# An autoencoder's last store, moved from one queue to two others and dealt out differently

## The chip, the core and the metric

The kernel runs on 1 core of one Trainium2 chip. The metric is the device time of one execution in microseconds (us). The core has the engines PE (TensorE), DVE (VectorE), ACT (ScalarE), POOL (GpSimd) and SP (SyncE), and 16 DMA engines that carry what the instruction queues of SP, ACT and POOL give them.

## The reference

```python
def reference(r_x, L0_rec_w, L0_rec_b):     # x: 1024 x 10202, w: 10202 x 32, b: 32
    h = jax.nn.sigmoid(x @ w + b)           # 1024 x 32
    y_pred = jax.nn.sigmoid(h @ w.T)        # 1024 x 10202
    return y_pred
```

Everything is float32. A row of x or y has 10202 numbers, 40,808 bytes. The kernel must read 41.8 MB of x and write 41.8 MB of y.

## The kernel before, in words

The 1024 rows are cut into 8 tiles (TILES) of 128 rows, one row per partition. The columns are cut into 5 chunks of 2048 (CHUNK); the last one overlaps its neighbour so that it is full. For each tile PE turns x chunk by chunk (line 348, through work_ps), DVE copies the turned blocks to SBUF (line 273), and PE multiplies them with w (line 355). Line 363 adds up four partial sums and line 230 makes h from them on ACT. Then PE makes the logits of each chunk (line 374) and ACT puts them through the sigmoid into y_sb (line 217, two instructions per chunk, each of which raises probs_ready by one).

Loads and stores go in two moves per tile (MOVES): columns 0 to 6143 (24,576 bytes per row, 3072 KB in all) and columns 6144 to 10201 (4058 columns, 16,232 bytes per row, 2029 KB). SP's queue issues the loads of x (lines 143, 161 and 139), two tiles ahead. ACT's queue issues all 16 stores, in `store` (lines 192 to 198), each as soon as probs_ready says that its chunks are done. The very last one is called for by line 263, behind the last sigmoid. At the end of the program SP waits for the four semaphores `stored` (lines 165 and 166), each of which counts one move of the even or of the odd tiles.

POOL builds two constants (ident and same_d) and clears bias_rows at the start, and has nothing to do after that.

Two decode steps of the last tile use work_ps beside logit_ps, since the encoder no longer needs it.

Of the kernel before, what the change touches and what calls it, by code (L numbers as in the profile page):

```python
# [5 lines left out]
def rec_autoencoder(nc: bass.Bass, x: bass.AP, w: bass.AP, b: bass.AP, y: bass.AP):  # L6
# [15 lines left out]
    ROWS, V = x.shape  # L22
    D = w.shape[1]
    P = 128
    G = P // D
    TILES = ROWS // P
# [10 lines left out]
    EVACS = 2  # L37
# [2 lines left out]
    MOVES = [0, 3]  # L40
    SECOND = [slice(0, 1), slice(1, 3), slice(3, 5)]
    W_FIRST = 2
    LATE = 1
    assert D == 32 and BLOCKS % (ROUND * CHUNK_ROUNDS) == 0 and TILES % 2 == 0 and TILES >= 4
    assert CHUNKS == 5
# [9 lines left out]
    def move_cols(k):  # L55

        return slice(MOVES[k] * CHUNK, V if k + 1 == len(MOVES) else MOVES[k + 1] * CHUNK)
# [6 lines left out]
    with ctx:  # L64
        def sb(name, shape, dt=f32):
            return ctx.enter_context(nc.sbuf_tensor(name, shape, dt))
# [4 lines left out]
        def sem(name):  # L71
            return ctx.enter_context(nc.semaphore(name))
# [5 lines left out]
        turned = sb("turned", [P, TURNED, ROUND * P])  # L78
        quarters = sb("quarters", [P, P])
        h_sb = sb("h_sb", [P, 2, P])  # L80
        bias_rows = sb("bias_rows", [P, D])
        bias = sb("bias", [P, D])
        warm = sb("warm", [1, 1])
# [30 lines left out]
        h_ready = sem("h_ready")  # L114
        logits_ready = sem("logits_ready")
        probs_ready = sem("probs_ready")
        stored = [sem(f"stored{i}") for i in range(2 * len(MOVES))]

        w_part = w_sb[:, 0:CHUNKS - 1, :, :].rearrange("p c m d -> p c (m d)")
# [15 lines left out]
        @block.sync  # L135
        def _(sp):
            def load(t, parity, k):
                cols = move_cols(k)
                sp.dma_start(x_sb[:, parity, cols], x_tiles[t, :, cols]).then_inc(x_loaded[parity * len(MOVES) + k], 16)

            def load_first(c):
                cols = slice(c * CHUNK, min(V, (c + 1) * CHUNK))
                sp.dma_start(x_sb[:, 0, cols], x_tiles[0, :, cols]).then_inc(x_first[c], 16)  # L143

            def tile_step(t, parity):
                for k in range(len(MOVES)):
                    sp.wait_ge(round_turned, ROUNDS * t + move_stop(k) * CHUNK_ROUNDS)
                    load(t + 2, parity, k)

            load_first(0)  # L150
            load_first(1)
            sp.dma_start(w_part[:, 0:W_FIRST, :], w_rows[:, 0:W_FIRST, :]).then_inc(w_loaded, 16)  # L152
            load_first(2)
            sp.dma_start(w_part[:, W_FIRST:, :], w_rows[:, W_FIRST:, :]).then_inc(w_more_loaded, 16)  # L154
            sp.dma_start(w_sb[:, CHUNKS - 1, :, :].rearrange("p m d -> p (m d)"), w_end_rows  # L155
                         ).then_inc(w_end_loaded, 16)
            load_first(3)
            load_first(4)
            for k, chunks in enumerate(SECOND):
                cols = slice(chunks.start * CHUNK, min(V, chunks.stop * CHUNK))  # L160
                sp.dma_start(x_sb[:, 1, cols], x_tiles[1, :, cols]).then_inc(x_second[k], 16)
            with sp.Fori(0, (TILES - 2) // 2) as i:
                for e in range(2):
                    tile_step(2 * i + e, e)
            for each in stored:
                sp.wait_ge(each, 16 * TILES // 2)

        @block.gpsimd
        def _(pool):
            steps = [0]  # L170

            def step(ins):
                steps[0] += 1
                ins.then_inc(pool_step, 1)
                pool.wait_ge(pool_step, steps[0])

            step(nc.gpsimd.memset(ident[:, :], 0.0))
            nc.gpsimd.affine_select(out=ident[:, :], in_=ident[:, :], compare_op=ALU.not_equal, fill=1.0,  # L178
                                    base=0, pattern=[[-1, P]], channel_multiplier=1).then_inc(ident_ready, 1)
            nc.gpsimd.memset(bias_rows[:, :], 0.0).then_inc(bias_zeroed, 1)  # L180
            step(nc.gpsimd.memset(same_d[:, :], 0.0))
            for g in range(G):
                v = same_d[:, :].rearrange("p (g d) -> p g d", d=D)
                ins = nc.gpsimd.affine_select(out=v, in_=v, compare_op=ALU.not_equal, fill=1.0,  # L184
                                              base=-g * D, pattern=[[0, G], [-1, D]], channel_multiplier=1)
                if g < G - 1:
                    step(ins)
            ins.then_inc(consts_ready, 1)

        @block.scalar  # L190
        def _(act):
            def store(t, parity, c):

                for k in range(len(MOVES)):
                    if c + 1 == move_stop(k):
                        act.wait_ge(probs_ready, EVACS * (CHUNKS * t + c + 1))
                        act.dma_start(y_tiles[t, :, move_cols(k)], y_sb[:, parity, move_cols(k)]  # L197
                                      ).then_inc(stored[parity * len(MOVES) + k], 16)

            def copy_round(r):  # L200

                act.wait_ge(round_turned, r + 1)
                if r >= TURNED:
                    act.wait_ge(round_summed, r + 1 - TURNED)
                nc.scalar.copy(turned[:, r % TURNED, :], turn_ps[r % TURN_BANKS][:, :]).then_inc(round_copied_act, 1)  # L205

            def probs(t, parity, c, uses, logits=logit_ps):
                if uses is not None and c in MOVES:
                    act.wait_ge(stored[parity * len(MOVES) + MOVES.index(c)], 16 * uses)
                act.wait_ge(logits_ready, CHUNKS * t + c + 1)  # L210
                cols = y_sb[:, parity, chunk_cols(c)].rearrange("p (g v) -> p g v", v=BANK)
                per = G // EVACS

                for n, e in enumerate((1, 0) if c == CHUNKS - 1 else (0, 1)):
                    if n and c == CHUNKS - 1:
                        act.wait_ge(probs_ready, EVACS * (CHUNKS * t + c))
                    nc.scalar.activation(cols[:, e * per:(e + 1) * per, :],  # L217
                                         logits[:, e * per * BANK:(e + 1) * per * BANK].rearrange(
                                             "p (g v) -> p g v", v=BANK),
                                         ACT.Sigmoid).then_inc(probs_ready, 1)  # L220
                    if n == 0 and (uses is not None or c or parity):

                        if c:
                            store(t, parity, c - 1)
                        else:
                            store(t - 1, 1 - parity, CHUNKS - 1)

            def hidden(t, parity):
                act.wait_ge(sum_ready, t + 1)
                nc.scalar.activation(h_sb[:, parity, :], sum_ps[:, P:2 * P], ACT.Sigmoid,  # L230
                                     bias=bias[:, 0:1]).then_inc(h_ready, 1)

            def tile_step(t, parity, late_uses, uses):
                hidden(t - 1, 1 - parity)
                for c in range(CHUNKS):
                    if c < LATE:
                        probs(t - 2, parity, CHUNKS - LATE + c, late_uses)
                    else:
                        probs(t - 1, 1 - parity, c - LATE, uses)


            act.wait_ge(bias_zeroed, 1)
            act.dma_start(bias_rows[0:P:D, :], bass.AP(tensor=b.tensor, offset=b.offset, ap=[[0, G], [1, D]])
                          ).then_inc(bias_loaded, 16)
            act.wait_ge(ident_ready, 1)
            nc.scalar.activation(warm[0:1, 0:1], ident[0:1, 0:1], ACT.Sigmoid)  # L246
            for r in range(1, ROUNDS, 2):
                copy_round(r)
            act.wait_ge(bias_ready, 1)
            hidden(0, 0)  # L250
            for c in range(CHUNKS - LATE):
                probs(0, 0, c, None)
            tile_step(2, 0, None, None)
            tile_step(3, 1, None, 1)
            with act.Fori(0, (TILES - 4) // 2) as i:
                tile_step(2 * i + 4, 0, i + 1, i + 1)
                tile_step(2 * i + 5, 1, i + 1, i + 2)
            last = (TILES - 1) % 2
            hidden(TILES - 1, last)
            probs(TILES - 2, 1 - last, CHUNKS - 1, TILES // 2 - 1)  # L260
            for c in range(CHUNKS):
                probs(TILES - 1, last, c, TILES // 2 - 1, logit_ps if c % 2 else work_ps)
            store(TILES - 1, last, CHUNKS - 1)

        @block.vector
        def _(dve):
# [185 lines left out]
```

## Time and profile before

| what | value |
|---|---|
| median of 3 runs | 209.25 us (209.18 to 209.36) |
| the profiled execution's own time | 209.14 us |
| its span, from the first to the last instruction | 207.3 us |
| outside the span | 1.8 us |
| PE busy | 178.2 us (86%) |
| DVE busy | 101.2 us (49%) |
| ACT busy | 86.5 us (42%) |
| POOL busy | 2.1 us (1%) |
| moved by DMA | 85.06 MB, mean 410 GB/s |

The busy shares are averages over the whole span. The share of the DMA engines stands apart, by 40 slices of the span, and is read as the mean over 16 engines: a share of 1.00 means that all 16 were moving packets, and one engine alone is 1/16, or 0.06. A packet here is one row of a transfer, or a 4-byte mark that an engine writes behind its part of a transfer and that raises the transfer's semaphore; such marks count under "under 512 B".

### The profile page before, as it was taken

Reading aid. Unit: us, or ns where it says so; the run is one execution under the profiler, and the core shown is the slowest. Engines: PE = TensorE matmul, PEld = TensorE weight load, DVE = VectorE, ACT = ScalarE, POOL = GpSimd, SP = SyncE. Lnnn points to the kernel's source line nnn. Section 1 sums busy time; section 2 is a strip of 40 time slices with the busy share of each in tenths; the row PEclk is TensorE's granted clock in tenths of the full one; section 3 lists DMA queues with packets and bytes.
Section 4 is the critical chain, followed back from the end, with each engine's and each line's share of the span. In section 5 each row is a group of like instructions: output and inputs, shape, how many; then the busy total and the mean of one; then the engine's idle time right before and its main releaser. Section 6 shows DMA issues by size and latency. Waiting matters only on the chain.

```text
span 207.3 us, 5479 instructions
## 1 busy us (share of the span) xinstructions
PE 178.2 (86%) x2272; PEld 130.2 (63%) x2272; DVE 101.2 (49%) x166; ACT 86.5 (42%) x100; POOL 2.1 (1%) x12
## 2 busy tenths in 40 slices
PE   7885989999999999999999999999999999662000
PEld 6865777766777677776677767777677776310000
DVE  0461966655566545665466654666446664000000
ACT  2331303333653345534454434544354533698000
POOL 4000000000000000000000000000000000000000
PEclk9996999999999999999999999999999999999555
DMA  6999999999999999999999999999999999999990
GB/s 223 425 409 434 423 425 447 411 439 404 435 418 435 428 425 420 427 411 442 431 423 436 417 428 436 425 432 431 422 433 423 439 441 406 424 405 451 412 385 25
DMA packets 5893, 85.06 MB, mean 410 GB/s; under 512 B 633, under 2 KB 633, under 8 KB 1401
## 3 DMA queue, kind: packets, MB, share of 16 engines
q1 hardware_dynamic: 3568, 43.10, 49.5%
q10 hardware_dynamic: 2312, 41.79, 47.3%
q8 instruction: 9, 0.15, 0.3%
q14 instruction: 4, 0.02, 0.0%
HBM read 43.10 MB, written 41.79 MB: 409 GB/s over the span
## 4 chain that ended last, share of the span: by engine, by line
PE 77%; DMA 7%; ACT 5%; SPq 1%; issue 1%; DVE 0%; ACTq 0%; DVEq 0%
PE work_ps L348 39%; PE logit_ps L374 18%; PE work_ps L355 18%; DMA x_sb<-in_r_x_dram 7%; ACT y_sb L217 5%; PE work_ps L363 2%; SPq L143 1%; SPq L155 0%; SPq L154 0%; SPq L152 0%; ACTq L197 0%; ACT h_sb L230 0%; DVE w_sb L307 0%; DVE quarters L279 0%; DVE w_sb L308 0%
## 5 line engine op out<-in xcount | busy, mean ns | idle before, releaser
L273 DVE COPY turned<-work_ps 128x512 f32<-128x512 f32 x150 | 93.8, 683 | 73.5 <-PE work_ps L348 73.3
L348 PEld LDWEIGHTS work_ps<-ident,x_sb 128*128 128x128 f32 x640 | 80.1, 196 | 30.0 <-issue 20.7
L217 ACT ACTIVATE y_sb<-logit_ps 128x1024 f32<-128x1024 f32 x74 | 71.8, 1025 | 63.4 <-PE logit_ps L374 61.2
L348 PE MATMUL work_ps<-ident,x_sb 128*128 128x128 f32 x640 | 90.5, 292 | 4.4 <-DMA x_sb<-in_r_x_dram 3.6
L374 PE MATMUL logit_ps<-w_cols,h_sb 32*128 32x512 f32 x296 | 42.2, 640 | 2.3 <-ACT y_sb L217 2.3
L355 PE MATMUL work_ps<-turned,w_sb 128*32 128x128 f32 x1280 | 43.2, 276 | 0.0
L355 PEld LDWEIGHTS work_ps<-turned,w_sb 128*32 128x32 f32 x1280 | 32.5, 109 | 5.5 <-issue 0.8
L374 PEld LDWEIGHTS logit_ps<-w_cols,h_sb 32*128 32x128 f32 x296 | 11.6, 183 | 11.0 <-issue 6.7
L230 ACT ACTIVATE h_sb<-work_ps,bias 128x128 f32<-128x128 f32 x8 | 2.9, 368 | 23.5 <-PE work_ps L363 23.5
L205 ACT COPY turned<-work_ps 128x512 f32<-128x512 f32 x10 | 5.9, 586 | 15.1 <-PE work_ps L348 15.1
L363 PEld LDWEIGHTS work_ps<-quarters,same_d 128*128 128x128 f32 x16 | 2.4, 188 | 6.0 <-DVE quarters L279 5.2
L217 ACT ACTIVATE y_sb<-work_ps 128x1024 f32<-128x1024 f32 x6 | 6.0, 1094 | 0.0
L374 PE MATMUL work_ps<-w_cols,h_sb 32*128 32x512 f32 x24 | 3.4, 638 | 1.9 <-ACT y_sb L217 1.4
L396 PE MATMUL work_ps<-ident 128*128 128x128 f32 x16 | 3.7, 424 | 1.5 <-POOL ident L178 1.5
L284 DVE STREAM_TRANSPOSE w_cols<-w_sb 128x512 f32<-128x512 f32 x5 | 4.9, 1029 | 0.0
L363 PE MATMUL work_ps<-quarters,same_d 128*128 128x128 f32 x16 | 3.9, 326 | 0.4 <-DVE quarters L279 0.4
L396 PEld LDWEIGHTS work_ps<-ident 128*128 128x128 f32 x16 | 3.3, 226 | 1.5 <-POOL ident L178 1.5
L279 DVE COPY quarters<-work_ps 128x128 f32<-128x128 f32 x8 | 2.3, 292 | 2.8 <-PE work_ps L355 2.1
L374 PEld LDWEIGHTS work_ps<-w_cols,h_sb 32*128 32x128 f32 x24 | 1.0, 183 | 3.7 <-ACT y_sb L217 3.0
L246 ACT ACT_TABLE_LOAD x1 | 1.3, 1283 | 2.7 <-issue 2.7
L184 POOL TENSOR_SCALAR_AFFINE_SELECT same_d<-same_d 128x128 f32<-128x128 f32 x4 | 1.2, 308 | 0.6
L307 DVE MEMSET w_sb<- 2x320 f32 x1 | 0.3, 325 | 0.1
(11 smaller groups left out, 1.8 us busy)
## 6 DMA issues: line engine op xcount, KB each, us to landing
out_dram<-y_sb ACTq DMA_DIRECT2D x8, 3072.0 KB, 21.4
x_sb<-in_r_x_dram SPq DMA_DIRECT2D x6, 3072.0 KB, 23.8
out_dram<-y_sb ACTq DMA_DIRECT2D x8, 2029.0 KB, 22.3
x_sb<-in_r_x_dram SPq DMA_DIRECT2D x7, 2029.0 KB, 25.5
x_sb<-in_r_x_dram SPq DMA_DIRECT2D x5, 1024.0 KB, 9.9
x_sb<-in_r_x_dram SPq DMA_DIRECT2D x1, 2048.0 KB, 22.2
w_sb<-in_L_rec_w_dram SPq DMA_DIRECT2D x2, 512.0 KB, 9.2
x_sb<-in_r_x_dram SPq DMA_DIRECT2D x1, 1005.0 KB, 15.8
```

What stands on the lines that cost most here:

```text
L143: sp.dma_start(x_sb[:, 0, cols], x_tiles[0, :, cols]).then_inc(x_first[c], 16)
L205: nc.scalar.copy(turned[:, r % TURNED, :], turn_ps[r % TURN_BANKS][:, :]).then_inc(round_copied_act, 1)
L217: nc.scalar.activation(cols[:, e * per:(e + 1) * per, :], logits[:, e * per * BANK:(e + 1) * per * BANK].rearrange("p (g v) -> p g v", v=B ...
L230: nc.scalar.activation(h_sb[:, parity, :], sum_ps[:, P:2 * P], ACT.Sigmoid, bias=bias[:, 0:1]).then_inc(h_ready, 1)
L273: nc.vector.tensor_copy(turned[:, slot, :], bank[:, :]).then_inc(round_copied, 1)
L279: nc.vector.tensor_copy(quarters[:, :], sum_ps[:, 0:P]).then_inc(quarters_copied, 1)
L284: nc.vector.transpose(w_cols[:, c, :].rearrange("k (i m) -> k m i", i=D), w_sb[:, c, :, :]).then_inc(w_cols_ready, 1)
L348: ins = nc.tensor.transpose(bank[:, j * P:(j + 1) * P], blocks[:, m, :], ident[:, :])
L355: ins = nc.tensor.matmul(sum_ps[j * D:(j + 1) * D, 0:P], w_sb[:, c, r % CHUNK_ROUNDS * ROUND + j, :], turned[:, (parity * ROUNDS + r) % TU ...
L363: nc.tensor.matmul(sum_ps[:, P:2 * P], same_d[:, :], quarters[:, :], start=True, stop=True).then_inc(sum_ready, 1)
L374: ins = nc.tensor.matmul(logits[:, g * BANK:(g + 1) * BANK], h_sb[at, parity, :], w_cols[at, c, :], start=True, stop=True)
L396: nc.tensor.transpose(turn_ps[0][:, 0:P], ident[:, :], ident[:, :])
```

## The change

The last store, that of tile 7's second move (128 rows of 4058 columns), is taken from ACT's queue. Rows 0 to 125 are stored by one transfer from POOL's queue, with max_dma_last_dim at 8116 bytes, so that each row goes in two pieces of 2029 columns. Rows 126 and 127 are stored by a transfer from SP's queue. Both wait for probs_ready to reach its last value. POOL's queue also gets two small transfers, from x in DRAM into a spare tensor: one of 7 rows of 2 times 8 bytes ahead of the store, right behind the constants, and one of 11 such rows behind the store. The store's size in pieces and the numbers 7, 126 and 11 are bound together by the asserts in the diff. SP waits for four more semaphores at the end, and for one increment less of the old one.

```diff
+    AHEAD, WIDE_ROWS, BEHIND = 7, 126, 11
+    HALF = (V - MOVES[1] * CHUNK) // 2
+    assert 2 * HALF == V - MOVES[1] * CHUNK and WIDE_ROWS % 14 == 0 and (AHEAD + 14 + BEHIND) % 16 == 0
...
+        spare = sb("spare", [P, 16])
...
+            end = (TILES - 1) % 2 * len(MOVES) + len(MOVES) - 1
+            rest = slice(WIDE_ROWS, P)
+            sp.wait_ge(probs_ready, EVACS * CHUNKS * TILES)
+            sp.dma_start(y_tiles[TILES - 1, rest, move_cols(1)], y_sb[rest, (TILES - 1) % 2, move_cols(1)]
+                         ).then_inc(rest_stored, 16)
             for each in stored:
-                sp.wait_ge(each, 16 * TILES // 2)
+                sp.wait_ge(each, 16 * (TILES // 2 - (each is stored[end])))
+            sp.wait_ge(rest_stored, 16)
+            sp.wait_ge(wide_stored, 16)
+            sp.wait_ge(moved_ahead, 16)
+            sp.wait_ge(moved_behind, 16)
...
+            def move_few(rows, col):
+
+                return nc.gpsimd.dma_start(spare[0:rows, col:col + 8].rearrange("p (a b) -> p a b", b=4)[:, :, 0:2],
+                                           x_tiles[0, 0:rows, 0:8].rearrange("p (a b) -> p a b", b=4)[:, :, 0:2])
...
             ins.then_inc(consts_ready, 1)
+
+
+            move_few(AHEAD, 0).then_inc(moved_ahead, 16)
+            pool.wait_ge(probs_ready, EVACS * CHUNKS * TILES)
+            wide = slice(0, WIDE_ROWS)
+            nc.gpsimd.dma_start(y_tiles[TILES - 1, wide, move_cols(1)], y_sb[wide, (TILES - 1) % 2, move_cols(1)],
+                                max_dma_last_dim=4 * HALF).then_inc(wide_stored, 16)
+            move_few(BEHIND, 8).then_inc(moved_behind, 16)
...
                 probs(TILES - 1, last, c, TILES // 2 - 1, logit_ps if c % 2 else work_ps)
-            store(TILES - 1, last, CHUNKS - 1)
```

On ACT, the end of the program was this before the change. The sigmoids write y_sb, and the two DMA rows are the last tile's two stores.

```order
105 L217 ACTIVATE y_sb<-logit_ps 128x1024 [waits logits_ready,stored3]
106 L197 DMA out_dram<-y_sb 128x6144 [waits probs_ready]
107 L217 ACTIVATE y_sb<-logit_ps 128x1024
108 L217 ACTIVATE y_sb<-work_ps 128x1024 [waits logits_ready]
109 L217 ACTIVATE y_sb<-work_ps 128x1024 [waits probs_ready]
110 L197 DMA out_dram<-y_sb 128x4058 [waits probs_ready]
```

Row 110 is gone after the change; the rows ahead of it stay as they are, with other line numbers. On POOL, the end of the program is this after the change; the rows behind AFFINE_SELECT are new.

```order
11 L207 AFFINE_SELECT same_d<-same_d 128x128 [waits pool_step] x4
12 L197 DMA spare<-in_r_x_dram 7x2x2
13 L217 DMA out_dram<-y_sb 126x2x2029 [waits probs_ready]
14 L197 DMA spare<-in_r_x_dram 11x2x2
```

The store of 126 rows stands between the two small transfers. On SP, the end of the program is this after the change, where before only the branch with its waits for the four `stored` semaphores followed the loop.

```order
25 L171 COMPARE_AND_BRANCH
26 L177 DMA out_dram<-y_sb 2x4058 [waits probs_ready]
27 L68 UNCONDITIONAL_BRANCH [waits rest_stored,wide_stored,stored3,moved_ahead,stored2,moved_behind,stored1,stored0]
```

Row 26 is the store of the two rows that are left.

## Rows read from the trace of the kernel before

**Rows 1.** The page: queues with packets, MB, share of 16 engines; total; slices.

```profile
GB/s 223 425 409 434 423 425 447 411 439 404 435 418 435 428 425 420 427 411 442 431 423 436 417 428 436 425 432 431 422 433 423 439 441 406 424 405 451 412 385 25
DMA packets 5893, 85.06 MB, mean 410 GB/s; under 512 B 633, under 2 KB 633, under 8 KB 1401
...
q10 hardware_dynamic: 2312, 41.79, 47.3%
q8 instruction: 9, 0.15, 0.3%
q14 instruction: 4, 0.02, 0.0%
```

**Rows 2.** Timeline of 190 to 207.3: start us, us, engine, line, what.

```profile
189.19 2.06 ACT L217 ACTIVATE y_sb<-work_ps 128x1024 f32<-128x1024 f32 x2
191.28 0.34 ACTq L197 DMA_DIRECT2D out_dram<-y_sb  x1
```

**Rows 3.** SP's waits at line 166: duration ns min/median/max, first and last start us.

```profile
L166 SPq EVENT_SEMAPHORE  x2: 17/22/28, 202.0 to 206.9; - x2
```

**Rows 4.** Stretches of the tail: engines' busy time, clock, share of DMA engines, GB/s.

```profile
192.00:193.00 1.00, 0.00 (x0) 0.00 (x0) 0.00 (x0) 0.00 (x0) 0.00 (x0) 0.50 0.95 401
...
200.00:201.00 1.00, 0.00 (x0) 0.00 (x0) 0.00 (x0) 0.00 (x0) 0.00 (x0) 0.50 1.01 430
201.00:202.00 1.00, 0.00 (x0) 0.00 (x0) 0.00 (x0) 0.00 (x0) 0.00 (x0) 0.50 0.65 276
202.00:203.00 1.00, 0.00 (x0) 0.00 (x0) 0.00 (x0) 0.00 (x0) 0.00 (x0) 0.50 0.15 65
203.00:204.00 1.00, 0.00 (x0) 0.00 (x0) 0.00 (x0) 0.00 (x0) 0.00 (x0) 0.50 0.08 32
204.00:205.00 1.00, 0.00 (x0) 0.00 (x0) 0.00 (x0) 0.00 (x0) 0.00 (x0) 0.50 0.04 16
205.00:206.00 1.00, 0.00 (x0) 0.00 (x0) 0.00 (x0) 0.00 (x0) 0.00 (x0) 0.50 0.08 32
```

**Rows 5.** DMA packets: 201.65:201.95, 202.05:202.25, 202.75:202.85; rate in 40 slices: 203.10:203.30.

```profile
DMA packets 10, 0.00 MB, mean 0 GB/s; under 512 B 10, under 2 KB 10, under 8 KB 10
...
DMA packets 5, 0.03 MB, mean 162 GB/s; under 512 B 3, under 2 KB 3, under 8 KB 3
...
DMA packets 1, 0.00 MB, mean 0 GB/s; under 512 B 1, under 2 KB 1, under 8 KB 1
...
GB/s 0 0 0 0 0 0 0 0 0 0 0 0 0 0 1 0 0 0 0 0 0 0 0 0 0 0 0 0 0 0 0 0 0 0 0 0 0 0 0 0
```

**Rows 6.** DMA in 203.3 to 206.45: rate in 40 slices of it, and the packets.

```profile
GB/s 206 0 0 0 0 0 0 0 206 0 0 0 0 0 0 0 206 0 0 0 0 0 0 206 0 0 0 0 0 0 0 206 0 0 0 0 0 0 0 0
DMA packets 6, 0.08 MB, mean 26 GB/s; under 512 B 1, under 2 KB 1, under 8 KB 1
```

**Rows 7.** DMA packets begun in 196.80:197.40, 197.90:198.40 and 201.48:201.56, in this order.

```profile
DMA packets 29, 0.28 MB, mean 475 GB/s; under 512 B 13, under 2 KB 13, under 8 KB 13
...
DMA packets 15, 0.21 MB, mean 422 GB/s; under 512 B 2, under 2 KB 2, under 8 KB 2
...
DMA packets 3, 0.03 MB, mean 406 GB/s; under 512 B 1, under 2 KB 1, under 8 KB 1
```

**Rows 8.** DMA issues of 0:97 (queue 8), then 176:207 (queue 8): packets, MB, share.

```profile
q8 instruction: 8, 0.13, 0.5%
...
q8 instruction: 1, 0.02, 0.2%
```

**Rows 9.** ACT's issues of stores: duration ns min/median/max; then issue to landing.

```profile
L197 ACTq DMA_DIRECT2D out_dram<-y_sb x16: 338/344/365, 47.1 to 191.3; - x16
...
DMA to landing us min/median/max: 12.5/21.5/30.9
```

**Rows 10.** POOL's timeline, its last row.

```profile
1.82 1.66 POOL L184 TENSOR_SCALAR_AFFINE_SELECT same_d<-same_d 128x128 f32<-128x128 f32 x4
```

**Rows 11.** DMA packets of 6:11, mostly of 8 KB, and of 100:150, of 16 and 24 KB.

```profile
DMA packets 483, 2.08 MB, mean 416 GB/s; under 512 B 37, under 2 KB 37, under 8 KB 293
...
DMA packets 1189, 21.46 MB, mean 429 GB/s; under 512 B 138, under 2 KB 138, under 8 KB 138
```

More of the change, by code:

```diff
@@ L116, in rec_autoencoder @@
         probs_ready = sem("probs_ready")
+        wide_stored = sem("wide_stored")
+        rest_stored = sem("rest_stored")
+        moved_ahead = sem("moved_ahead")
+        moved_behind = sem("moved_behind")
         stored = [sem(f"stored{i}") for i in range(2 * len(MOVES))]
```

## Prediction

> **What bounds the kernel now.** I first looked at the rate of the DMA engines over the span. From the second slice to the last but one it lies between 385 and 451 GB/s, and in the last slice of 5.2 us it falls to 25 [rows 1]. So the kernel is bound by its transfers, except at the end. The timeline shows where the instructions end: the last sigmoid is done at 191.3 us, ACT issues the last store at 191.28, and no engine has any work after that [rows 2]. The remaining 15.7 us to 207.3 are the draining of stores. SP's last two events on line 166 stand at 202.0 and 206.9 [rows 3]. The first is the store before the last (of the same semaphores), the second the last store, and the span ends 0.4 us later.
>
> The tail by stretches tells how evenly it drains. Until 201 us the share is about 1.00, which is all 16 engines. It is 0.65 in 201 to 202, 0.15 in 202 to 203, and then between 0.04 and 0.08, one engine of 16 being 0.06 [rows 4]. The marks that each engine writes behind its part say who is done when: 10 in 201.65 to 201.95, 3 in 202.05 to 202.25, 1 near 202.8, and 1 in slice 15 of 203.10 to 203.30, which is 203.17 [rows 5]. After 203.3 there are five rows and one mark [rows 6]. That makes 16. The five rows begin in slices 1, 9, 17, 24 and 31 of 0.079 us each, so 30 slices for four steps or some 0.6 us per row, one after another: **one engine, alone, for the last 3.1 us**. It finishes at about 206.4, some 4.6 us behind the first ten.
>
> It was just as late before the last store. Of the store ahead of it 13 engines wrote their mark in 196.8 to 197.4, 2 in 197.9 to 198.4 and the last one at 201.5 [rows 7]. From 201.5 it does its share of the last store, 8 rows (128 rows over 16 engines), in 206.4 - 201.5 = 4.9 us, or 0.61 us per row. I call it the late engine, and those that end at 203.2 and 202.8 the second and third. Where would a fixed engine lose its time? Queue 8 moved instructions, 9 packets, 0.15 MB in all [rows 1], 8 of them in the first 97 us and one more in the tail's run-up [rows 8]: 16 KB each, which at 0.61 us per 16 KB is 5.5 us if one engine carries them all. The trace does not name DMA engines, so this is a likely reading and no more. It matters because it makes the late engine the same in each execution.
>
> **The change part by part.** *ACT's issue goes.* Its 0.34 us [rows 9] stood behind everything ACT had to do, and the two new issues start on POOL and SP at the same event, so 0.
>
> *The share of rows.* The code's assert asks that 126 be a multiple of 14 and that 7 + 14 + 11 be a multiple of 16. That is the arithmetic of a store that goes on 14 engines, 9 rows each, beginning at the eighth of 16 because seven places were used ahead of it. It would use places 7 to 15 and 0 to 4 and leave out 5 and 6. The 11 rows behind bring the count to 32. No row of before shows a transfer from POOL's queue, so this is a condition, and its failure is a rival below. Under it:
> - If the late engine is at place 5 or 6, it is done at 201.5 with the store ahead [rows 7], and drops out of the end.
> - The other engines have 9 rows in place of 8, +0.61 us. The first ten end at about 201.9 + 0.6 = 202.5, the next three at 202.8, the third engine at about 202.8 + 0.6 = 203.4 and the second at 203.2 + 0.6 = 203.8, unless one of these is the other place left out (then the second's 8 rows go, and 203.4 is the end).
> - SP's two rows, if they go to two engines, put one more row on each: 202.5 + 0.6 = 203.1, hidden under the above, or 204.4 if one of them is the second engine.
>
> The end of the data thus lies between 203.4 and 204.4, against 206.4 before. I take 203.7, near the case in which only the late engine matters: **-2.7 us**.
>
> *Pieces.* 252 pieces of 8,116 bytes instead of 126 rows. Packets of mostly 8 KB ran at 416 GB/s in one stretch, rows of 16 and 24 KB at 429 in another [rows 11], so 3% at most on the 5.5 us of this store: between 0 and 0.2 us. I take 0.1.
>
> *POOL's issue.* Its queue starts at 191.3, and by then a backlog keeps the engines full until about 196.9, when the 13 would begin the last store [rows 4, 7]. The cover is 5.6 us. Not shown: how long POOL takes to write out 252 pieces. ACT's issue of 128 rows took 0.34 us [rows 9], so twice that is the low end. The high end is that nothing of it overlaps with the draining after 196.9. I take it as hidden. Pieces that come early run beside the backlog and change the order of the bytes and not their number.
>
> *The 7 rows ahead* come behind POOL's last constant at 3.5 us [rows 10], where POOL has nothing else to do: 0. *The 11 rows behind* are 22 pieces of 8 bytes and their marks, and SP now waits for them too. They cost between 0 and about one small transfer's time if they end last. I take 0.1. *SP's four more waits* took 17 to 28 ns each before [rows 3]: 0.1 us. Nothing is queued behind POOL's and SP's waits for probs_ready but these transfers.
>
> **The sum**: -2.7 + 0.1 + 0.1 + 0.1 = -2.4 us. On the profiled execution's 209.14 us it gives 206.7. The median of the runs shown is 0.1 higher, so I predict **206.8 us**.
>
> **What a page says of it.** The Trainium skill, "DMA: Bandwidth & Descriptors", in the section on why a DMA increments its semaphore by 16 and not by 1, says that a transfer takes the largest number of engines up to 16 that divides its slowest dimension, and that GpSimd's transfers on fewer than 16 take the next engines in turn. By that 126 rows go on 14, which is the condition above and -2.4 us. The same section has an exception, in which some plain GpSimd copies use 16 engines with the row count divided by 16 and rounded up, 8 here. By that the late engine keeps its 8 rows and nothing is gained; it stands among the rivals. No row of before decides between them. The page's rules for kernel authors also say that spreading transfers over SP, ACT and GpSimd does not help bandwidth. The full rate until 201 us agrees [rows 4], but that rule would make the change worth 0 only if the end were a matter of total bandwidth, and it is one of 1/16 of it.
>
> **The rivals.**
> 1. *The store goes on all 16 engines with 8 rows each* (or the two orders fall so that the late engine still has 8). Then 206.4 stays the end, with 0.1 to 0.3 us for the added waits: 209.3. For it speaks that all transfers of 128 rows here go on 16; against it, that 126 is no multiple of 16. Chance 0.12.
> 2. *The late engine is not at place 5 or 6.* This is the one on the other side. It has 9 rows from 201.5: 201.5 + 9 x 0.61 = 207.0, +0.6 us, and 1.2 if it is also one of SP's two. With 0.3 for waits and pieces the time is 209.25 + 0.9 = 210.1, up to 210.8. It decides if the late engine is among the 14. With places drawn at random that would be 14 of 16; but seven rows ahead and eleven behind have no other reading than two chosen places. Chance 0.11.
> 3. *POOL writes its pieces slowly.* It has 15.1 us from 191.3 to 206.4 before it loses against the old end: 60 ns for each of 252 pieces. At 40 ns it ends at 201.4 and the last engines follow within a piece or two, so most of the gain stays. At 100 ns it is 216.5, slower by 10 us. POOL's slowest row is 0.3 to 0.4 us for a whole 128x128 tile [rows 10], which does not measure this. Chance 0.04.
>
> **How the numbers follow.** The forecast has a chance of 0.73, and its own range is 206.1 to 207.7: from the end of data at 203.4 with no added costs (209.25 - 3.0 = 206.2) to the end at 204.4 with 0.4 us of them (207.7). The range for 8 in 10 reaches on to the first rival: 206.1 to 209.4. Rivals 2 and 3 lie above it. A measurement of this kernel can tell about 0.2%, 0.4 us, from no change. Faster is the forecast's 0.73. The same is rival 1, 0.12. Slower is rivals 2 and 3, 0.15.
>
> **What would show it.** In the changed kernel's profile a queue of POOL has 252 pieces of 8 KB; its first pieces start before 197. The share of the DMA engines falls within 201.5 to 204, with no stretch of 3 us at 0.06. The last marks come at 203.4 to 204.4 and SP's last wait ends half a us later. If a lone engine still runs from 203 to 206.4, rival 1 holds; to 207 or 207.6, rival 2; if the share sags with many engines between 193 and 201 and pieces come slowly, rival 3. The prediction is wrong at its root if the late engine in the unprofiled runs is another one, or none.

## The result, and the profile after

The changed kernel takes 212.3 us (median of 4 runs, 212.09 to 212.46) against 209.22 for the kernel before on the same chip. The ratio is 1.0144, 95% interval 1.0131 to 1.0156: **3.1 us slower**, where 2.4 us faster was forecast, and outside the range. The profiled execution has a span of 210.3 us.

The engines did what they did before, and the issues stand where they were meant to. Timeline of the changed kernel (start us, us, what):

```profile
190.23 0.34 SPq L177 DMA_DIRECT2D out_dram<-y_sb  x1
190.52 0.77 POOL L217 DMA_DIRECT2D out_dram<-y_sb  x1 [186.02 <-ACT y_sb L248]
191.28 0.57 POOL L197 DMA_DIRECT2D spare<-in_r_x_dram  x1
```

That is 1 us earlier than [rows 2]; the loss arises behind it. The tail by stretches, which answers to [rows 4] (last two columns: share of the 16 DMA engines, GB/s):

```profile
193.00:194.00 1.00, 0.00 (x0) 0.00 (x0) 0.00 (x0) 0.00 (x0) 0.00 (x0) 0.50 1.13 459
195.00:196.00 1.00, 0.00 (x0) 0.00 (x0) 0.00 (x0) 0.00 (x0) 0.00 (x0) 0.50 1.00 319
197.00:198.00 1.00, 0.00 (x0) 0.00 (x0) 0.00 (x0) 0.00 (x0) 0.00 (x0) 0.50 0.88 342
199.00:200.00 1.00, 0.00 (x0) 0.00 (x0) 0.00 (x0) 0.00 (x0) 0.00 (x0) 0.50 0.86 333
201.00:202.00 1.00, 0.00 (x0) 0.00 (x0) 0.00 (x0) 0.00 (x0) 0.00 (x0) 0.50 1.02 365
202.00:203.00 1.00, 0.00 (x0) 0.00 (x0) 0.00 (x0) 0.00 (x0) 0.00 (x0) 0.50 0.44 179
203.00:204.00 1.00, 0.00 (x0) 0.00 (x0) 0.00 (x0) 0.00 (x0) 0.00 (x0) 0.50 0.38 90
204.00:205.00 1.00, 0.00 (x0) 0.00 (x0) 0.00 (x0) 0.00 (x0) 0.00 (x0) 0.50 0.04 16
206.00:207.00 1.00, 0.00 (x0) 0.00 (x0) 0.00 (x0) 0.00 (x0) 0.00 (x0) 0.50 0.06 24
208.00:209.00 1.00, 0.00 (x0) 0.00 (x0) 0.00 (x0) 0.00 (x0) 0.00 (x0) 0.50 0.08 32
```

Two things differ. From 195 us on, when POOL's pieces start, the rate is 319 to 365 GB/s until 202, where the kernel before had more than 400 until 201. Two of its stretches:

```profile
195.00:196.00 1.00, 0.00 (x0) 0.00 (x0) 0.00 (x0) 0.00 (x0) 0.00 (x0) 0.50 1.15 492
199.00:200.00 1.00, 0.00 (x0) 0.00 (x0) 0.00 (x0) 0.00 (x0) 0.00 (x0) 0.50 0.97 414
```

And the lone engine at the end is still there. The DMA packets of 206.15 to 209.22, rate in 40 slices first, answer to [rows 6]:

```profile
GB/s 106 0 0 0 106 0 0 0 106 0 0 0 106 0 0 0 106 0 0 0 106 0 0 0 106 0 0 0 106 0 0 0 106 0 0 0 106 0 0 0
DMA packets 11, 0.08 MB, mean 26 GB/s; under 512 B 1, under 2 KB 1, under 8 KB 11
...
q0 software_dynamic: 10, 0.08, 6.2%
q10 hardware_dynamic: 1, 0.00, 0.0%
```

Queue 10 is ACT's and queue 0 POOL's. One engine writes its mark for ACT's store only now, at 206.2 (201.5 before, [rows 7]), and then carries ten pieces of the last store by itself. So it is the late engine, and it is not left out. SP's wait for the POOL store (line 182), in place of [rows 3], ends with it:

```profile
L182 SPq EVENT_SEMAPHORE  x1: 28/28/28, 209.6 to 209.6; - x1
```

Its time can be taken apart. With 9 rows and nothing else it would end at 201.5 + 9 x 0.61 = 207.0. It ends at 209.2. In the trace's packets it takes a row of ACT's and a piece of POOL's in turn from 195.1 us on, so that eight of its 18 pieces are done by 206.2, in time that ACT's rows lose. This changes the order and not the sum. What changes the sum are its last two rows of ACT's store, begun at 201.56 and 203.88: they took 2.02 and 2.00 us, where such rows took 0.92 us before. These are the 2.2 us over 207.0, a cost the forecast had no term for. Why they took so long stays open. During most of the second one only one other engine had packets, and its pieces took their usual 0.31 us.

### The profile page after: what moved, and what is told of

Same layout as the page of the kernel before. It is cut to its first block, busy times and chain, and to the rows that moved or that the text cites. A ratio compares the mean times of both kernels' runs of the same rounds, so it can differ in the third digit from the quotient of the medians.

```text
span 210.3 us, 5484 instructions
## 1 busy us (share of the span) xinstructions
PE 176.9 (84%) x2272; PEld 128.5 (61%) x2272; DVE 101.3 (48%) x166; ACT 86.5 (41%) x100; POOL 4.1 (2%) x15
## 4 chain that ended last, share of the span: by engine, by line
PE 75%; DMA 7%; ACT 5%; SPq 1%; issue 1%; ACTq 1%; DVE 0%; POOL 0%; POOLq 0%; DVEq 0%
PE work_ps L378 38%; PE logit_ps L404 18%; PE work_ps L385 18%; DMA x_sb<-in_r_x_dram 7%; ACT y_sb L248 5%; PE work_ps L393 2%; SPq L152 1%; ACTq L68 0%; POOL out_dram L217 0%; POOLq L68 0%; SPq L164 0%; SPq L163 0%; SPq L161 0%; ACTq L228 0%; ACT h_sb L261 0%
## 5 line engine op out<-in xcount | busy, mean ns | idle before, releaser
L378 PEld LDWEIGHTS work_ps<-ident,x_sb 128*128 128x128 f32 x640 | 78.3, 195 | 30.7 <-issue 20.7
L378 PE MATMUL work_ps<-ident,x_sb 128*128 128x128 f32 x640 | 89.2, 288 | 4.6 <-DMA x_sb<-in_r_x_dram 3.8
L217 POOL DMA_DIRECT2D out_dram<-y_sb x1 | 0.8, 768 | 186.0 <-ACT y_sb L248 186.0
L197 POOL DMA_DIRECT2D spare<-in_r_x_dram x2 | 1.2, 623 | 0.3 <-issue 0.3
```

Source lines behind the costliest of these rows:

```text
L378: ins = nc.tensor.transpose(bank[:, j * P:(j + 1) * P], blocks[:, m, :], ident[:, :])
```

## The experiments

All ratios are to the kernel before on the same chip. "Places" are the 16 DMA engines in the order in which POOL's queue uses them. There were two theories at first: A, the late engine simply stands at another place than the two left out, and B, POOL's queue itself costs about 2 us.

**Other places left out.** Only two numbers change.

```diff
-    AHEAD, WIDE_ROWS, BEHIND = 7, 126, 11
+    AHEAD, WIDE_ROWS, BEHIND = 4, 126, 14     # e1; in e2: 6, 126, 12; in e10: 5, 126, 13
```

> Seven rows ahead become four, eleven behind become fourteen, so the two places left out by the 126 rows are 2 and 3 instead of 5 and 6. In the changed kernel's trace five DMA engines end with an 8-byte packet where eleven end with a 16-byte one, and the late engine is one of the five, which I read as places 0 to 4. Theory A (the late engine is simply at another place than the two left out): if it is at 2 or 3, it drops out of the end, the data end at 204 to 205 and the time is 206.5 to 208; if it is at 4, 0 or 1, the time stays at 212.3. Theory B (POOL's own queue costs some 2 us wherever rows go): even with the late engine left out the time is 208.5 or more.

Measured: 211.05 us, ratio 1.0089 (1.0064 to 1.0115), between theory A's two figures and 1.3 us under the change. In its trace's packets the engine with the last mark of ACT's store (204.05 us) is again among the 14 and ends last, at 208.1. Nothing tells why this costs less than in the change.

> Six rows ahead and twelve behind: places 4 and 5 are left out. Theory A: 206.5 to 208 if the late engine is at place 4, and 212.3 if it is at 0 to 3. Theory B: 208.5 or more in either case. Exactly one of this kernel and the one with four rows ahead should gain under theory A, unless the late engine is at place 0 or 1.

Measured: 208.73 us, ratio 0.9966 (0.9949 to 0.9983). This one gains, though less than theory A's 206.5 to 208. Its time also lies in theory B's band.

> Five rows ahead, thirteen behind: places 3 and 4 are left out. The traces with four, six and seven rows ahead put the late engine at place 4, so this kernel leaves it out too, as the one with six (208.7). Theory A: 208 to 209. If the late engine is not at place 4 after all: 210.5 or more.

Measured: 208.67 us, ratio 0.9984 (0.9966 to 1.0002), inside 208 to 209, but its gain over the kernel before is not clear of noise. The profiled execution, 207.8 us, was its fastest, and shows what was meant: nothing after 205 us, no lone engine (same columns as above).

```profile
202.00:203.00 1.00, 0.00 (x0) 0.00 (x0) 0.00 (x0) 0.00 (x0) 0.00 (x0) 0.50 0.61 219
203.00:204.00 1.00, 0.00 (x0) 0.00 (x0) 0.00 (x0) 0.00 (x0) 0.00 (x0) 0.50 0.30 114
204.00:205.00 1.00, 0.00 (x0) 0.00 (x0) 0.00 (x0) 0.00 (x0) 0.00 (x0) 0.50 0.14 57
205.00:206.00 1.00, 0.00 (x0) 0.00 (x0) 0.00 (x0) 0.00 (x0) 0.00 (x0) 0.50 0.00 0
```

| places left out | time, us |
|---|---|
| 2 and 3 | 211.05 |
| 3 and 4 | 208.67 |
| 4 and 5 | 208.73 |
| 5 and 6 (the change) | 212.3 |

The late engine is at place 4, next to the two that the change leaves out. The last packets in the traces say the same. A row of the small transfer behind the store is one packet of 16 bytes. The late engine has none of them in the changed kernel, where the 11 rows go to places 5 to 15, and it has one with four rows ahead, where the 14 rows go to places 2 to 15. In both it carries pieces of the store. Only place 4 fits all of it.

**The split without POOL's queue, and POOL's queue without the split.**

```diff
-            store(TILES - 1, last, CHUNKS - 1)
+            act.wait_ge(probs_ready, EVACS * CHUNKS * TILES)
+            act.dma_start(y_tiles[TILES - 1, 0:126, move_cols(1)], y_sb[0:126, last, move_cols(1)]
+                          ).then_inc(stored[last * len(MOVES) + 1], 16)
...
+            sp.dma_start(y_tiles[TILES - 1, 126:P, move_cols(1)], y_sb[126:P, (TILES - 1) % 2, move_cols(1)]
+                         ).then_inc(rest_stored, 16)
```

> The kernel before, with its last store cut into 126 rows on ACT's queue and 2 on SP's, and nothing on POOL's. This is the change's split without its queue. If 126 rows go on 14 DMA engines here too and the late one is among them, it has 9 rows: 0.61 us more, 209.8 (theory A's price of a ninth row). The changed kernel took 3.1 us more than before, so theory B expects that 2.5 of these are missing here; if instead this kernel is also at 212, the split alone makes the loss.

Measured: 212.84 us, ratio 1.0165 (1.0141 to 1.0188). No POOL queue, and all of the loss. In the trace's packets the late engine's last row of the store ahead took 3.16 us instead of 0.92. Its nine rows of the last store followed from 204.65 to 210.07 us at the usual 0.60 us each.

```diff
-            wide = slice(0, WIDE_ROWS)
+            wide = slice(0, P)
...
-            move_few(AHEAD, 0).then_inc(moved_ahead, 16)
-            move_few(BEHIND, 8).then_inc(moved_behind, 16)
```

> All 128 rows from POOL's queue in two pieces each, no small transfers, nothing on SP's. With 8 rows on each of 16 DMA engines only the queue differs from before. Theory A expects 209.3 to 209.6. Theory B expects about 211.7, that is, the changed kernel less the 0.6 us of a ninth row.

Measured: 209.44 us, ratio 1.0006 (0.9996 to 1.0015). POOL's queue and the pieces cost nothing that can be told from noise. Theory B falls, and A's 0.6 us for a ninth row is too small by far. Three stretches of the tail in each (share of the DMA engines and GB/s last). First the split on ACT's queue:

```profile
198.00:199.00 1.00, 0.00 (x0) 0.00 (x0) 0.00 (x0) 0.00 (x0) 0.00 (x0) 0.50 0.90 358
199.00:200.00 1.00, 0.00 (x0) 0.00 (x0) 0.00 (x0) 0.00 (x0) 0.00 (x0) 0.50 0.94 349
200.00:201.00 1.00, 0.00 (x0) 0.00 (x0) 0.00 (x0) 0.00 (x0) 0.00 (x0) 0.50 0.87 341
```

Then all 128 rows from POOL's queue:

```profile
198.00:199.00 1.00, 0.00 (x0) 0.00 (x0) 0.00 (x0) 0.00 (x0) 0.00 (x0) 0.50 1.03 431
199.00:200.00 1.00, 0.00 (x0) 0.00 (x0) 0.00 (x0) 0.00 (x0) 0.00 (x0) 0.50 0.93 390
200.00:201.00 1.00, 0.00 (x0) 0.00 (x0) 0.00 (x0) 0.00 (x0) 0.00 (x0) 0.50 1.11 463
```

So dealing 126 rows over 14 engines lowers the rate on either queue. That gave a new theory, C: an engine gets other rows than in a transfer of 128, and two engines then read the same part of SBUF.

**The same rows per engine, but other rows.**

```diff
-            store(TILES - 1, last, CHUNKS - 1)
+            act.wait_ge(probs_ready, EVACS * CHUNKS * TILES)
+            for half in range(2):
+                rows = slice(half * P // 2, (half + 1) * P // 2)
+                act.dma_start(y_tiles[TILES - 1, rows, move_cols(1)], y_sb[rows, last, move_cols(1)]
+                              ).then_inc(half_stored[half], 16)
```

> The kernel before, with the last store issued from ACT as two transfers of 64 rows, 0 to 63 and 64 to 127. Each DMA engine still has 8 rows, on the same queue, but in two lots of 4 that are other rows than those of one 128-row transfer. Theory C (what slows the transfers of 126 rows is that rows go to other DMA engines than in a transfer of 128 rows, and that two engines then read from the same part of SBUF): packets of 0.61 us are stretched, the rate falls well under the 400 GB/s that all-POOL stores of 128 rows kept, and the time is 211 to 214. If only the number of rows on the late engine counts (theory A): 209.3 to 209.7, with one more issue of 0.34 us hidden.

Measured: 211.1 us, ratio 1.0087 (1.0065 to 1.0109). There is one transfer more, and each engine still has 8 rows, but other ones, and the rate is halved. The DMA packets of 198 to 202 us in this kernel, and then those of 198 to 201 in the kernel before; all rows but three in each belong to the last store:

```profile
DMA packets 59, 0.90 MB, mean 225 GB/s; under 512 B 5, under 2 KB 5, under 8 KB 5
...
q10 hardware_dynamic: 59, 0.90, 95.8%
```

```profile
DMA packets 79, 1.29 MB, mean 430 GB/s; under 512 B 1, under 2 KB 1, under 8 KB 1
...
q10 hardware_dynamic: 79, 1.29, 100.9%
```

The share is full in both. 54 rows fill 0.958 x 16 x 4 us, 1.1 us each; 78 rows fill 1.009 x 16 x 3 us, 0.62 us each. Over the whole store by halves, some 35 of the 128 rows kept 0.61 us, 54 took about twice that, and the mean is 1.05 us. So the half of theory C that says that other rows on an engine slow the transfer is shown. That the engines then meet at the same part of SBUF is its explanation. The Trainium skill gives one for SBUF, "SBUF — State Buffer", section "Door 1: The DMA port swizzle": 16 ports of 8 partitions, of which rows 0 to 63 reach only 8. By it 64 rows have half the rate, and 225 against 430 GB/s agrees. "DMA: Bandwidth & Descriptors", section "The descriptor swizzle", adds that in a transfer of 128 partitions each engine serves one port. That rule spoke against this change, since a transfer of 126 rows on 14 engines cannot keep to it. The runs vary the rows of SBUF and of y together, so that it is SBUF's side is the page's account and not separated here.

**Only one place left out.**

```diff
-    AHEAD, WIDE_ROWS, BEHIND = 6, 126, 12
+    AHEAD, WIDE_ROWS, MIDDLE = 5, 120, 4
...
-            move_few(BEHIND, 8).then_inc(moved_behind, 16)
+            move_few(MIDDLE, 8).then_inc(moved_behind, 16)
+            rest = slice(WIDE_ROWS, P)
+            nc.gpsimd.dma_start(y_tiles[TILES - 1, rest, move_cols(1)], y_sb[rest, (TILES - 1) % 2, move_cols(1)],
+                                max_dma_last_dim=4 * HALF).then_inc(rest_stored, 16)
```

> Five rows ahead, then 120 rows, which go 8 each on 15 places and leave out place 4 alone, then four short rows and the last 8 rows, on places 8 to 15. No DMA engine has more than 9 rows, 8 on half of them, and none has SP's rows. If only the late engine's place and the rows per engine counted (theory A), this is the best dealing: data end near 204.5, 207.3 us. Theory C: with lots of 8 rows in a row, engines four places apart read the same part of SBUF at the same time, as in the store by halves of 64 rows; packets of 8,116 bytes take 0.6 us instead of 0.31, the rate is near 250 GB/s, and the time is over 209.3.

SP's transfer is taken out here. Measured: 209.97 us, ratio 1.0042 (1.0019 to 1.0064). By rows per engine this is the best dealing, and it loses. Busy engines move half the bytes:

```profile
199.00:200.00 1.00, 0.00 (x0) 0.00 (x0) 0.00 (x0) 0.00 (x0) 0.00 (x0) 0.50 1.08 203
...
203.00:204.00 1.00, 0.00 (x0) 0.00 (x0) 0.00 (x0) 0.00 (x0) 0.00 (x0) 0.50 0.83 244
```

**Size of the pieces**, both made from the kernel with six rows ahead.

```diff
-                                max_dma_last_dim=4 * HALF).then_inc(wide_stored, 16)
+                                ).then_inc(wide_stored, 16)                             # e8
+                                max_dma_last_dim=4 * QUARTER).then_inc(wide_stored, 16) # e11
```

> The kernel with six rows ahead, with the 126 rows in one piece of 16,232 bytes each and not in two. If the pieces do nothing, the time is within 0.4 us of 208.7 and the same two places are left out. If whole rows are dealt otherwise (8 rows on each of 16 DMA engines), the late engine has 8 rows again and the time is 209.3.

Measured: 211.48 us, ratio 1.0097 (1.0078 to 1.0117), a time that neither reading gave. But the edit changes the dealing too. Followed packet by packet, the engines carry 8 of the whole rows each and not 9, so no place is left out. The trace has 50 packets of 4 bytes on queue 0 against 84 with half rows: there the two engines that are left out write 18 each in place of pieces, here 2 stand in for the two rows that are missing to 128. The late engine has its 8 rows again. It moves the last two alone, with its mark for ACT's store (queue 10) between them; these are the packets of 206.8 to 208.8:

```profile
DMA packets 6, 0.03 MB, mean 16 GB/s; under 512 B 4, under 2 KB 4, under 8 KB 4
...
q0 software_dynamic: 5, 0.03, 3.9%
q10 hardware_dynamic: 1, 0.00, 0.0%
```

So this run does not tell what the size of a piece is worth. It is a further dealing, in lots of 8 neighbouring rows as in the one before, and slow like it: busy engines moved 195 GB/s.

```profile
200.00:201.00 1.00, 0.00 (x0) 0.00 (x0) 0.00 (x0) 0.00 (x0) 0.00 (x0) 0.50 0.99 195
```

> Six rows ahead, and the 126 rows in four pieces of 4,056 bytes instead of two of 8,116; two columns that are left over go by SP's queue as 126 short packets. Whole rows took 211.5 us and two pieces 208.7 with the same places left out. Theory D: where two DMA engines read the same part of SBUF, or one engine has two queues, the turns go by pieces, and shorter ones hold up the late engine's rows of 24,576 bytes less; 207.5 to 208.5. If the gain from pieces is exhausted or their cost shows: 208.7 to 209.5.

Measured: 209.37 us, ratio 1.001 (1.000 to 1.002), in the second band. But the packets did not get smaller. The store is 252 packets of 8,112 bytes in the trace, two quarters in each, and queue 0 has as many packets as with halves. Here are quarters and then halves, over the whole span:

```profile
q0 software_dynamic: 368, 2.05, 2.6%
...
q0 software_dynamic: 368, 2.05, 2.6%
```

So theory D is not tested by it. What the run adds to the kernel with halves is SP's transfer of the columns left over, 126 short packets, and it is 0.9 us slower by the ratios.

The dealings in one table, with the mean time of a row (both pieces together) in the packets of the profiled execution:

| last store | time, us | mean of a row, us |
|---|---|---|
| 128 rows, ACT (before) | 209.22 | 0.61 |
| 128 rows, POOL | 209.44 | 0.62 |
| 126 on 14 engines, POOL (the change) | 212.3 | 0.66 |
| 126 on 14 and 2, ACT and SP | 212.84 | 0.66 |
| 126 on 14, POOL, places 3 and 4 left out | 208.67 | 0.69 |
| 120 on 15 and 8 on 8, POOL | 209.97 | 0.93 |
| 126 whole rows on 16, POOL | 211.48 | 0.97 |
| 64 and 64, ACT | 211.1 | 1.05 |

**The last two rows elsewhere.** SP's transfer is taken out and POOL's queue gets this behind the store; the second kernel has 5, 126, 5, 6.

```diff
+    AHEAD, WIDE_ROWS, MIDDLE, BEHIND = 6, 126, 2, 8
...
+            move_few(MIDDLE, 16).then_inc(moved_middle, 16)
+            rest = slice(WIDE_ROWS, P)
+            nc.gpsimd.dma_start(y_tiles[TILES - 1, rest, move_cols(1)], y_sb[rest, (TILES - 1) % 2, move_cols(1)],
+                                max_dma_last_dim=4 * HALF).then_inc(rest_stored, 16)
             move_few(BEHIND, 8).then_inc(moved_behind, 16)
```

> The kernel with six rows ahead, which leaves out places 4 and 5 (208.7), with its last two rows taken from SP's queue and put on POOL's, behind a small transfer of two rows so that they fall on places 6 and 7. In the trace of the 208.7 us kernel the last DMA engine to end (206.4) is one of places 0 to 3, and the engines with SP's rows end their ACT part late too. Theory A: without that tenth row it ends at 205.6, the time is 207.9. Theory C expects less, 208.2 to 208.7, as the shifted rows still share.

Measured: 209.88 us, ratio 1.0035 (1.0017 to 1.0052), worse than both theories said, and by the ratios 1.4 us worse than with SP's two rows. One engine ends alone, the two pieces of the extra row last.

> Five rows ahead (places 3 and 4 left out, 208.7), with the last two rows on POOL's queue behind a short transfer of five rows, so that they fall on places 8 and 9 and not on SP's two engines. The like with places 6 and 7 took 209.9, and there the last engine to end was one with a tenth row that was itself late. If that was all (theory A), two engines that are on time can take it: 208.0 to 208.6. If the tenth row is slow because it comes last on POOL's queue behind a short transfer, or because it falls on SBUF rows that others read (theory C): 208.8 to 210.

Measured: 209.57 us, ratio 1.001 (0.9999 to 1.0022), in the second band. By the ratios this is 0.5 us worse than with SP's two rows, but the two intervals overlap. So the two rows are better on SP's queue, which moves them first, in the kernel with six rows ahead, and probably in the one with five; that their place behind POOL's store is the reason is not separated from the rows' part of SBUF.

**Where the lateness comes from.**

```diff
+            pe.wait_ge(probs_ready, EVACS * (CHUNKS * TILES - 1))
+            for _ in range(64):
+                nc.tensor.matmul(logit_ps[0:D, 0:1], ident[:, 0:D], ident[:, 0:1], start=True, stop=True)
```

> The kernel before, with 64 small matmuls on PE at the very end, in the 18 us in which PE is idle; they are some 256 more instructions, so that PE's queue 8 should fetch one or two packets of 16 KB more. Their results go unused. Theory A reads the late engine as the one that carries queue 8: its last mark comes 0.6 us later per packet that it carries late enough, so 209.9 to 210.5. If the lateness is from something else, the packet falls on an engine that has time and the time stays at 209.3.

Measured: 210.19 us, ratio 1.0034 (1.0021 to 1.0047). The time is as theory A said, but the trace isn't. Queue 8 has its one packet more (DMA queues of 176 to 209):

```profile
q8 instruction: 2, 0.03, 0.4%
```

The late engine ended at 207.6 with the bulk of the marks at 203.1, so it was 4.5 us late, as before (4.6). Another engine's last mark, at 205.1, was 2.0 us behind the bulk, where the second engine had been some 1.4 us behind. The extra instruction packet therefore did not add to the late engine, and my reading that it carries all of queue 8 has no support. Why the bulk itself came 1.3 us later than before is not known; the extra packet took 0.95 us on one engine. What makes the engine at place 4 late stays open.

## Why the prediction was wrong

- *The tail is one engine, 4.6 us behind* was right: with that engine left out the lone stretch at the end is gone (places 3 and 4), with it among the 14 it is still there and ends later.
- *14 engines with 9 rows each, two places left out* was right: the times by place show it. Rival 1, eight rows on each of 16, did not occur.
- ***If the late engine is at place 5 or 6* is the step that failed.** It is at place 4. Rival 2, with a chance of 0.11, was the one that came; I had taken the two chosen places for a sign that they were the right ones, which no row said.
- Rival 2's price was also too small: 210.1, up to 210.8, and 212.3 came. The term 0.61 us for the ninth row was right in itself. Missing was what the dealing costs: the split on ACT's queue alone lost 3.5 us, of which the ninth row is 0.6, and in the changed kernel two rows of the late engine were stretched by 2.2 us in all.
- For the same reason the forecast's -2.4 us was not to be had even with the right places. *The other engines have 9 rows, +0.61 us* supposed that they keep their rate. With the late engine left out the data ended at 205.0 us (places 3 and 4) and 206.4 (places 4 and 5) in the profiled executions, where 203.4 to 204.4 was forecast, and the gain was 0.3 to 0.7 us, the lower figure not clear of noise.
- *Pieces: 0.1 us* agrees with 128 rows from POOL's queue (209.44). For 126 rows no run changes the pieces alone.
- *POOL's issue hidden* was right. The store was issued at 190.5 and its first pieces moved in 195 to 196, under the backlog's cover. Rival 3 did not occur.
- *Queue 8 as the cause of the lateness* was not borne out. Its price was off too: in the trace of the kernel before the 9 packets of 16 KB took 0.89 to 1.13 us each, 9.4 us in all and not 5.5.

## What to carry to other kernels

Where a queue's end is one late DMA engine, taking rows from it is worth trying, but find its place by a sweep and not by reading a number: one place off turned a small gain into 3 us of loss. Be slow to take a transfer off all 128 partitions while the DMA engines are full. Each of the other counts tried here (126, 120 and 8, 64 and 64) dealt the rows anew, and the rate fell from above 400 GB/s to between 195 and 390 in most stretches, even though the engines looked busy, so judge by GB/s and not by the share. And when an edit is meant to change one thing about a transfer, count its packets: one argument changed here decided whether 126 rows went on 14 engines or on 16.

## What the runs showed of the hardware

- POOL's store took 0.77 us to issue, and its first pieces moved some 4.5 us after the issue began, with all DMA engines busy; in 191.3 to 195.0 the trace has packets of ACT's queue alone.
- The same row can take twice as long or more under another dealing: 16,232 bytes took 0.61 us in the kernel before and often 1.2 to 1.3 us in the store by halves, and a row of 24,576 bytes took 0.92 us before and 2.0 us on the late engine of the changed kernel.
- The late engine of the changed kernel had work from two queues from 195.1 to 206.2 us, and took one packet from each in turn, a row of ACT's and a piece of POOL's.
- From POOL's queue, 126 rows in two pieces each went on 14 engines with 9 rows, and 126 whole rows on 16 engines with 8 rows or fewer. Pieces of 4,056 bytes went two to a packet.
- Some kernels with an uneven dealing scatter more: 207.8 to 209.4 us with places 3 and 4 left out, where the kernel before lay in 208.98 to 209.45. The changed kernel did not (212.09 to 212.46).
